# Moments turned in batch 0, routing products in an idle bank, and a down tile added later

### Which function is being tuned?

```python
def layer(x, ctx, ...):
    n = layernorm(x)
    q, k_new, v_new = n @ wq.T, n @ wk.T, n @ wv.T
    k, v = concat([ctx, k_new], 1), concat([ctx, v_new], 1)
    x = x + tanh(g_xattn) * (softmax(q @ k.T / sqrt(512)) @ v @ wo.T)
    h = layernorm(x)                                     # 2048 tokens
    w, idx = top_k(softmax(h @ gate_w.T), 8)             # 64 experts
    flat = scatter(w, idx)[:, inv_map]                   # token, group 8, 8
    scalar, soft = flat.sum(-1), softmax(where(flat == 0, -1e9, flat))
    xg = h[:, None] + einsum('ngi,ghi->ngh', soft, mask_up)
    a = silu(xg @ gate_proj.T) * (xg @ up_proj.T)        # inner width 352
    return x + tanh(g_ffn) * einsum('ng,ngh->nh', scalar, a @ down.T)
```

### What was edited?

In the batches: VectorE takes the statistics of four tiles in batch 0 (batch 1 and batch 2) instead of two, copies their moments at once, and TensorE turns them in batch 0 in bank 4; the other moments are turned in batch 1 as before. The rows of batch 2 are loaded earlier, are centred ahead of the scores of batch 1 and scaled between its two score tiles, and the low part of normalised rows is taken behind the flat weights. In the quads: routing products use the second bank of the other set instead of bank 7, with the waits that this asks for, and the fourth down tile is added in the next quad in all quads from 2 to the one before the last.

```diff
 def late_sum(q):
-    return 2 <= q < QUADS - 1 and q + 1 not in ROUTED_ON_ODD
+    return 2 <= q < QUADS - 1
...
+        def spare(q):
+            return BANKS[(q + 1) % 2][1]
...
-            sp.dma_start(xres[:, ST:2 * ST, :], x_tiles[:, ST:2 * ST, :]).then_inc(s_x1_in, 16)
+            sp.dma_start(xres[:, ST:3 * ST, :], x_tiles[:, ST:3 * ST, :]).then_inc(s_x1_in, 16)
...
# the DMA queue, behind the loads of context keys (b + 1)
+                    if b == 1:
+                        sp.wait_ge(s_stats, 2)
+                        sp.wait_ge(s_moments_out, 16)
+                        load_xt(2)
+                        load_moments(2)
# behind the loads of context values (b + 1)
+                if b == 0:
+                    store_moments(1)
                 if b == 1:
-                    sp.wait_ge(s_stats, 1)
-                    load_xt(2)
-                    store_moments()
-                    load_moments(2)
+                    sp.wait_ge(s_xt_in, 48)
+                    store_moments(2)
+                    sp.wait_ge(s_moments_out, 32)
...
# VectorE, batches
+            def keep_moments(t0, t1):
+                dve.wait_ge(s_const, 6)
+                step(nc.vector.tensor_copy(moment_cols[:, 0, t0:t1], mv[:, t0:t1, 0]))
+                nc.vector.tensor_copy(moment_cols[:, 1, t0:t1], rstd[:, t0:t1]).then_inc(s_stats, 1)
...
                 if part.first:
                     dve.wait_ge(s_x1_in, 16)
-                    norm_stats(ST, 2 * ST)
+                    norm_stats(ST, 3 * ST)
+                    keep_moments(ST, 3 * ST)
...
+                if part.second:
+                    norm_centre(b + 1)
                 for t in range(ST):
+                    if part.second and t == 1:
+                        norm_scale(b + 1)
                     dve.wait_ge(s_scores, 2 * b + t + 1)
...
-                if part.second:
-                    norm_rows(b + 1)
-                if part.ahead:
-                    norm_low(b + 1)
...
                 if part.route:
                     route_flat(r)
+                if part.ahead:
+                    norm_low(b + 1)
...
-                    norm_stats(2 * ST, NT)
-                    step(nc.vector.tensor_copy(moment_cols[:, 0], mv[:, :, 0]))
-                    nc.vector.tensor_copy(moment_cols[:, 1], rstd[:]).then_inc(s_stats, 1)
+                    norm_stats(3 * ST, NT)
+                    dve.wait_ge(s_moment_t, 1)
+                    keep_moments(3 * ST, NT)
...
# TensorE, batches
+                if part.second:
+                    pe.wait_ge(s_moment_sb, 1)
                 if part.back:
                     attend(b - 1)
...
                     if part.first and t == 0:
+                        moments_transpose(1, bank[4])
                         norm_transposes(1)
...
# TensorE, product_6, whose bank was the spare of the quad before
+                if q == 5:
+                    pe.wait_ge(s_centre, B)
+                if q in (6, 10):
+                    pe.wait_ge(s_wet_sb, B - 1 if q == 6 else B)
+                if q in (7, 11):
+                    pe.wait_ge(s_flat_sb, B - 1 if q == 7 else B)
+                if q in (9, 14, 20):
+                    pe.wait_ge(s_st_sb, {9: B - 2, 14: B - 1, 20: B}[q])
...
# TensorE, quads (likewise for the other routing products, and for their copies on ScalarE and VectorE)
                 if q in ROUTED_ON_ODD:
-                    pe.wait_ge(s_res, below)
+                    pe.wait_ge(s_c21, q)
                 if q == 4:
                     pe.wait_ge(s_logit_sb, B)
-                    logit_folds(7)
+                    logit_folds(spare(q))
...
                 for n in range(early):
-                    if n == 1 and q == 4:
-                        pe.wait_ge(s_centre, B)
-                    if n == 1 and q in (5, 9):
-                        pe.wait_ge(s_wet_sb, B - 1 if q == 5 else B)
-                    if n == 1 and q in (6, 10):
-                        pe.wait_ge(s_flat_sb, B - 1 if q == 6 else B)
-                    if n == 1 and q in (8, 13, 19):
-                        pe.wait_ge(s_st_sb, {8: B - 2, 13: B - 1, 19: B}[q])
                     down(below + n)
```

More of the change, by code:

```diff
@@ L435, in _, with store_moments @@
             weight(3)
-            sp.dma_start(xres[:, 2 * ST:NT, :], x_tiles[:, 2 * ST:NT, :]).then_inc(s_xr, 16)
+            sp.dma_start(xres[:, 3 * ST:NT, :], x_tiles[:, 3 * ST:NT, :]).then_inc(s_xr, 16)
             sp.dma_start(mu_raw[:], mask_up).then_inc(s_mu, 16)
-            def store_moments():
-                sp.wait_ge(s_moment_sb, 1)
+            def store_moments(n):
+                sp.wait_ge(s_moment_sb, n)
                 sp.dma_start(moments_dram.rearrange("w (t p) -> (w t) p", p=P), moment_rows[:]).then_inc(s_moments_out, 16)
-                sp.wait_ge(s_moments_out, 16)
             def load_moments(b):
@@ L673, in _ @@
             pool.wait_ge(s_const, 5)
+            nc.gpsimd.memset(moment_cols[:], 0.0).then_inc(s_const, 1)
+            pool.wait_ge(s_const, 6)
             def context_lo(b):
@@ L813, in norm_hi, with moments_copy @@
                     hi_of(s_xnt, s_xnt_hi, 2 * b + j + 1, xnt_hi[:, 2 * j:2 * j + 2, :], bank[2 + j][:])
+            def moments_copy(n, turned):
+                eng.wait_ge(s_moment_t, n)
+                nc.scalar.copy(moment_rows[:], turned[0:2 * NT, 0:P]).then_inc(s_moment_sb, 1)
             def norm_high(b):
@@ L854, in soft_copies, with soft_t_copy @@
                                soft_half.unsqueeze(2).broadcast_to([P, 2 * ST, 3, HALF_E])).then_inc(s_soft_hi, 1)
-            def soft_t_copy(r):
+            def soft_t_copy(r, at=7):
                 eng.wait_ge(s_st, r + 1)
-                nc.scalar.copy(soft_out[:], bank[7][:].rearrange("p (h n) -> p h n", h=2)).then_inc(s_st_sb, 1)
+                nc.scalar.copy(soft_out[:], bank[at][:].rearrange("p (h n) -> p h n", h=2)).then_inc(s_st_sb, 1)
             def group_a(quad):
@@ L922, in iteration @@
                 if part.second:
-                    eng.wait_ge(s_moment_t, 1)
-                    nc.scalar.copy(moment_rows[:], bank[2][0:2 * NT, 0:P]).then_inc(s_moment_sb, 1)
+                    eng.wait_ge(s_moments_out, 16)
+                    moments_copy(2, bank[2])
                 if not part.next:
@@ L934, in iteration @@
                     norm_hi(1)
+                    moments_copy(1, bank[4])
                 for t in range(ST):
@@ L1029, in _ @@
                 if q == 5:
-                    weights_copy(B - 2, at=7)
+                    weights_copy(B - 2, at=spare(q))
                     exponentials(tokens=B - 1, groups=B - 3)
@@ L1035, in _ @@
                 if q == 8:
-                    soft_t_copy(B - 3)
+                    soft_t_copy(B - 3, at=spare(q))
                 if q == 9:
-                    weights_copy(B - 1, at=7)
+                    weights_copy(B - 1, at=spare(q))
                     exponentials(groups=B - 2)
@@ L1043, in _ @@
                 if q == 13:
-                    soft_t_copy(B - 2)
+                    soft_t_copy(B - 2, at=spare(q))
                 if q == 15:
@@ L1050, in _ @@
                 if q == 19:
-                    soft_t_copy(B - 1)
+                    soft_t_copy(B - 1, at=spare(q))
                 if q in (13, 15, 17, 19):
@@ L1148, in norm_lo, with norm_centre @@
                     lo_of(s_xnt_hi, s_xnt_lo, 2 * b + j + 1, xnt_lo[:, at, :], bank[2 + j][:], xnt_hi[:, at, :])
-            def norm_rows(b):
+            def norm_centre(b):
                 dve.wait_ge(s_xt_in, 48 * (b - 1))
@@ L1156, in norm_rows, with norm_scale @@
                                             moments[:, 0:1].broadcast_to([P, 2, S]), ALU.subtract).then_inc(s_xt_steps, 1)
+            def norm_scale(b):
                 for j in range(2):
@@ L1380, in iteration @@
                     dve.wait_ge(s_xr, 16)
-                    norm_stats(2 * ST, NT)
-                    step(nc.vector.tensor_copy(moment_cols[:, 0], mv[:, :, 0]))
-                    nc.vector.tensor_copy(moment_cols[:, 1], rstd[:]).then_inc(s_stats, 1)
+                    norm_stats(3 * ST, NT)
+                    dve.wait_ge(s_moment_t, 1)
+                    keep_moments(3 * ST, NT)
                     constants()
             def constants():
-                dve.wait_ge(s_const, 5)
+                dve.wait_ge(s_const, 6)
                 step(nc.vector.tensor_scalar(row_group_i[:], row_i[:], HALF_E - 1, 3, ALU.bitwise_and,
@@ L1494, in _ @@
                 if q == 4:
-                    route_centre(B - 1, 7)
+                    route_centre(B - 1, spare(q))
                 if q == 6:
-                    route_flat(B - 2)
+                    route_flat(B - 2, at=spare(q))
                 if q == 10:
-                    route_flat(B - 1)
+                    route_flat(B - 1, at=spare(q))
                 dve.wait_ge(s_m7, q + 1)
@@ L1633, in transposes, with moments_transpose @@
```

(36 more changed lines are left out.)

### What does the profiler show before the change?

How to read it: one execution, slowest core, us unless ns; L and a number is a source line. 1 busy time by engine, 2 the same in 40 slices (tenths; PEclk the granted TensorE clock), 3 DMA queues, 4 the chain that set the end, 5 groups by cost and what they waited for, 6 DMA issues and landing times.

```text
span 1051.7 us, 14538 instructions
## 1 busy us (share of the span) xinstructions
PE 1041.6 (99%) x5381; PEld 888.4 (84%) x5381; DVE 758.5 (72%) x1329; ACT 390.9 (37%) x652; POOL 620.0 (59%) x546
## 2 busy tenths in 40 slices
PE   9999999999999999999999999999999999999998
PEld 9989998988988788878888878888888888888886
DVE  7876666687678798788788988766566566566565
ACT  5334333444434434243334334233333333333331
POOL 3112102224336977668788988768767777767661
PEclk9999999999999999999999999999999999999999
DMA  9233335466896214114223543693321220221202
GB/s 332 80 101 104 88 80 139 104 192 155 237 286 210 85 52 52 69 58 39 92 88 105 90 134 117 213 243 119 107 75 49 75 76 28 75 76 47 76 28 81
DMA packets 117382, 117.19 MB, mean 111 GB/s; under 512 B 21280, under 2 KB 98624, under 8 KB 117312
## 3 DMA queue, kind: packets, MB, share of 16 engines
q1 hardware_dynamic: 116880, 116.10, 38.1%
q10 hardware_dynamic: 432, 0.17, 0.1%
HBM read 84.58 MB, written 31.67 MB: 111 GB/s over the span
## 4 chain that ended last, share of the span: by engine, by line
PE 90%; DVE 8%; issue 1%; ACT 1%; POOL 0%; DVEq 0%; POOLq 0%
PE bank L85 36%; PE bank L1802 36%; PE bank L1611 9%; PE bank L1808 4%; PE bank L1816 2%; PE bank L1630 1%; DVE tmp L1447 1%; PE bank L1787 1%; DVE a_stack L1438 1%; PE bank L1682 1%; DVE xres L1454 1%; DVE a_stack L1436 1%; DVE tmp L1473 1%; DVE a_tmp L1430 1%; DVE tmp L1563 0%
## 5 line engine op out<-in xcount | busy, mean ns | idle before, releaser
L1802 PE MATMUL bank<-x2t,wgu_hi 128*128 128x512 f32 x1144 | 353.0, 390 | 0.0
L706 POOL TENSOR_TENSOR wgu_lo<-wgu_raw,wgu_hi 128x768 fp32r<-128x768 f32 (+2 forms) x143 | 221.0, 1553 | 84.8 <-ACT wgu_hi L865 82.4
L1802 PEld LDWEIGHTS bank<-x2t,wgu_hi 128*128 128x128 f32 x1144 | 214.8, 188 | 44.3
L1802 PE MATMUL bank<-x2t,wgu_lo 128*128 128x512 f32 x572 | 224.2, 392 | 0.8 <-DVE tmp L1505 0.8
L865 ACT CAST wgu_hi<-wgu_raw 128x512 fp32r<-128x512 f32 (+1 forms) x129 | 93.6, 727 | 222.9 <-PE bank L1808 185.6
L1454 DVE TENSOR_TENSOR xres<-xres,bank 128x512 f32<-128x512 f32 x175 | 119.6, 683 | 47.9 <-PE bank L85 47.3
L85 PE MATMUL bank<-wd_hi,at_second 128*128 128x512 f32 x336 | 130.7, 389 | 0.0
L1802 PEld LDWEIGHTS bank<-x2t,wgu_lo 128*128 128x128 f32 x572 | 107.4, 188 | 23.9 <-issue 1.9
L678 POOL TENSOR_TENSOR kt_lo<-ctxt_raw,kt_hi 128x256 fp32r<-128x256 f32 x32 | 24.8, 805 | 132.3 <-ACT kt_hi L873 132.3
L85 PE MATMUL bank<-wd_hi,at_first 128*128 128x512 f32 x256 | 99.8, 390 | 0.3 <-DVE xres L1454 0.3
L1447 DVE TENSOR_TENSOR tmp<-tmp,scalars 128x512 f32<-128x512 f32 x88 | 90.5, 1029 | 4.7 <-DMA scalars<-scals 1.7
(11 more groups left out here) (231 smaller groups left out, 2269.3 us busy)
## 6 DMA issues: line engine op xcount, KB each, us to landing
wgu_raw<-in_w_gate_up SPq DMA_DIRECT2D x43, 512.0 KB, 4.1
wd_raw<-in_w_down SPq DMA_DIRECT2D x22, 512.0 KB, 4.9
a_stacks<-a_stack SPq DMA_DIRECT2D x22, 192.0 KB, 1.9
a_stack<-a_stacks SPq DMA_DIRECT2D x22, 192.0 KB, 4.0
ctxt_raw<-in_ctx_t SPq DMA_DIRECT2D x8, 512.0 KB, 10.9
ctx_raw<-in_ctx SPq DMA_DIRECT2D x8, 512.0 KB, 7.3
x<-x_raw SPq DMA_DIRECT2D x8, 512.0 KB, 10.3
sums_raw<-x SPq DMA_DIRECT2D x16, 256.0 KB, 3.5
```

What stands on the lines that cost most here:

```text
L706: last = nc.gpsimd.tensor_tensor(wgu_lo[:, part], raw_of(quad)[:, part], f32(wgu_hi[:, part]), ALU.subtract)
L1802: last = nc.tensor.matmul(out_bank[:], stationary, moving, start=begins and n == 0, stop=n == len(pairs) - 1, skip_group_check=True)
```

### How fast was the old version?

| what | before |
|---|---|
| median of 3 runs | 1053.96 us |
| range | 1052.86 to 1062.65 us |
| profiled execution, its own time | 1053.56 us |
| its span in the profile | 1051.7 us |
| TensorE matmul busy | 1041.6 us (99%) |
| VectorE busy | 758.5 us (72%) |
| ScalarE busy | 390.9 us (37%) |
| GpSimd busy | 620.0 us (59%) |
| granted TensorE clock | 1.00 in every window read |

### Did it help?

New time over old: 0.9943, so faster.

| what | before | after |
|---|---|---|
| median | 1053.96 us | 1049.50 us |
| range of seven runs | 1052.86 to 1062.65 us | 1049.03 to 1050.23 us |
| ratio, 95% interval | | 0.9943 [0.9919, 0.9967] |
| profiled execution, own time | 1053.56 us | 1049.79 us |
| its span | 1051.7 us | 1048.0 us |

The kernel became 0.57% faster: 4.5 us by the medians, 3.8 us by the two profiled executions and by the shortest run of each kernel. The kernel before spreads by 10 us, the one after by 1.2 us.

The account below looks back on a forecast made before the run. TensorE was taken as the bound, matmuls filling 1041.6 of 1051.7 us. Gains of about 3.6 us less 1.4 us gave about 2.2 us off 1053.96, so 1051.6 us, between 1048.8 and 1055.0.

Parts of the forecast that it names:

- 3.0 us from the quads: Routed quads: other bank and later fourth-tile addition remove TensorE's waits for residual sums and masked tiles, winning 3 us.
- 0.6 us from the flat weights: Probabilities' transposes wait 0.7 us for the flat weights; moving the normalised rows' low part behind that copy wins perhaps 0.6.
- 1.4 us in batch 0: Batch 0: some 2 us more VectorE work against 0.8 slack costs about 1.2 us, extra transpose 0.1 to 0.3.
- what the prediction named first: Quads: TensorE's waits for residual sums (1.3 + 0.4 and 0.3 us) and late masked tiles (1.7 us) can be removed.
- I count 3 of these 3.7 us as won.: Quads: of 3.7 us listed waits of routing and soft products, 3 us counted as gained.
- The rival: Routed quads' waits only move to other matmuls, while some 4 us of batch delays reach TensorE: 1057 us; no separate chance.
- 0.69 us of VectorE: Quads: putting the fourth down tile behind the masked tile takes one 0.69 us addition out of VectorE's way.
- 0.8 us of slack: Batch 0: next normalised rows' low part ended at 34.9 us, scores at 35.7 us, leaving 0.8 us before TensorE waits.
- The earlier moments: Batch 1: no listed TensorE wait would be shortened by the earlier moments, so they were given nothing.

### Why the direction was right and the size wrong

The prediction gave 2.2 us net: 3.0 us from the quads and 0.6 us from the flat weights, less 1.4 us in batch 0. (2.2 us off 1053.96 is 1051.8 us; it says 1051.6. The 214 ns it names between two products of 512 columns are 0.23 us in the profile.) Measured were 4.5 us by the medians, 3.8 us by the profiled executions. Direction and place were right, and 1049.5 us lies inside 1048.8 to 1055.0 us; the terms were mis-sized.

**The main cause** is what the prediction named first, and it is larger: TensorE's waits in the quads that hold routing are gone, worth 3.9 us from start to start of its matmuls, where the whole span became 3.7 us shorter (the rest nearly cancels). With the quads changed and the batches as before, the quads gained the same 3.9 us and the kernel ran in as little as 1049.36 us; with the batches changed alone it took 1054.47 us, exactly the time of the kernel before beside it.

**The step that failed: "I count 3 of these 3.7 us as won."** The 3.7 us are the idle time that the list of waits names for TensorE's routing products and its products with the masked tile, and the prediction took them for the price of these waits. Of the 3.7 us, 1.3 us never went: the long wait for a masked tile near 606 us is not in a routed quad and stands in the profile after. The other 2.4 us cost 3.85 us, as six gaps of idle time each cost 0.18 to 0.39 us more from one start to the next: listed durations of TensorE overlap. The Trainium skill's page "Perfetto Trace Analysis", section "Tensor Engine Instruction (MATMUL, LD_WEIGHTS)", says that the profiler estimates a matmul's end and does not observe it; the trace fits this, as matmuls of 256 columns are listed with 0.28 us and start 0.12 us apart.

That term was 0.85 us short, and the miss is larger. In the profiled pair 0.5 us more are luck: the first transposes, which no edit touches, ran that much sooner in the execution after. The medians differ by 0.7 us more than the profiled pair; the spread of the kernel before leaves room for that, and the prediction did not price it at all.

**The rival had its half.** The prediction's other side was that the waits only move on to other matmuls. With the other bank alone, the fourth tile added as before, just this happened in part: the routing waits vanished, the two short waits for the masked tile rose from 0.19 and 0.24 us to 0.80 and 0.75 us, 1.2 us were won in the quads and the kernel took 1053.67 us. The prediction treated the later addition as a matter of 0.69 us of VectorE; it decides 2.7 of the 3.9 us. In turn, that place alone, with the routing products left in bank 7, made 1105.36 us. Only together do the two parts pay: the bank frees TensorE from the sum, and the sum's new place frees the masked tile.

**Batch 0: near in size, by luck, and on another path.** The prediction charged 1.4 us for the statistics and copies that VectorE takes earlier, and 1.2 us were lost from start to start. They reached TensorE at the scores, through the key's low part, which ended 1.5 us later, and not at the next keys, which wait for the low part of the next normalised rows and where the prediction had counted 0.8 us of slack. And the size varies: in the four other profiled kernels with these statistics and copies 0.1, 0.3, 0.8 and 3.9 us were lost there, the least where the first transposes had run latest.

**The flat weights: right in the trace, wrong in what matters.** The prediction gave 0.6 us for moving the low part of the normalised rows behind the flat weights, for which TensorE waited. Those two waits went, some 1.0 us from start to start, and 0.8 us came back as two waits for the copy of the turned shares. But the prediction saw this move only as that wait. Putting the low part back ahead of the residual took 1051.91 us (1050.08 to 1061.75), 2.4 us more in the median than the changed kernel, and the intervals of the two ratios overlap. What its place goes with is the long executions: with the low part early, 18 of 71 runs took more than 5 us over the shortest of their kernel; with it late, none of 41. In the one long execution that was profiled TensorE waited 6.2 us in batch 6, on account of a store that landed late. No such wait shows in the one profile from which the prediction was made, though the range of 1052.86 to 1062.65 us beside it was a sign that something in that kernel varies.

**The earlier moments** were given nothing, and brought nothing measurable in the time: with the quads and the low part's place alone the kernel took 1049.95 us, ratio 0.9940 [0.9915, 0.9965], against 0.9943 [0.9919, 0.9967] with everything. They do something in the trace: without them the late low part of batch 2's rows held TensorE up by 1.1 us in that kernel's profiled execution, and with them it does not; against this stands what they cost in batch 0.

What stays open: why the store of x2's low part takes 5 us at one time and 13 us at another, whether all long executions hold that wait, and how much of the 4.5 us of the medians, beyond the 3.8 us of the profiled pair, is due to it.

### What carries over to other kernels?

Price a stall of a full TensorE by the starts of the matmuls around it, less the usual distance of two starts: here six stalls listed at 2.4 us were worth 3.85 us. When a wait is removed, look for the next one its engine meets: here freeing the routing products was worth 1.2 us until the addition ahead of the masked tile was moved too, and 3.9 us with it. A wide range beside a clean profile says that the profile may lack a wait; profile more than one execution before judging the parts that touch the DMA queue.

### What did the runs show of the hardware?

With the routing products left in bank 7 and the sum moved, TensorE idled 3.8 to 5.0 us at eight places, and behind each it did not go on at its former rate. The granted clock was 0.86 from 402 to 450 us, that is, part of the stretch at the lower of the two levels (1.2 GHz), where the stretches from 0 to 374 and from 590 to 684 us, ahead of the first of these waits and of the last, have 1.00 (2.4 GHz). In quad 4 ten starts in a row of products of 512 columns lay 0.40 to 0.43 us apart, where 0.23 us is usual. Over the eight places the slower starts cost 1.6 to 2.8 us each and 17.3 us in all, beside 36.7 us for the waits themselves. Other waits did the same in two other kernels: behind 6.2 us of waiting in batch 6 the clock was 0.50 from 252 to 256 us, and behind 1.9 us in batch 0 it was 0.72 from 30.8 to 37 us. Behind 1.5 us in batch 6, with the low part put back, it stayed at 1.00 from 244 to 256 us.

A store of 512 KB on the same queue, x2's low part in batch 6, landed between 5.1 and 13.2 us after its issue, in kernels whose loads ahead of it are issued at different times.
